# Flag sums first on TensorE, part copies behind four counts, and a reordered end, in a top-k cross-attention and expert FFN kernel

## The diff under test

In the loop TensorE does the flag sums (`marks`) ahead of the value products (`values_of`) and adds the parts after three weight steps; ScalarE copies the second half's parts after four counts of round 0 where it was after two, and writes the heads out after three exponentials. At the end the output bias is added by TensorE, as a product of a row of ones with the bias row, where GpSimd added it to the input rows; VectorE normalizes ahead of ordering group 30; ScalarE counts ahead of copying the normalized transposes; the flags of the last group are summed and fetched earlier.

```diff
-        bob = sb("bob", [P, D])
+        bob = sb("bob", [1, D])
+        row1 = sb("row1", [1, P])
...
             pool.memset(c_half, -0.5)
-            for h in range(B):
-                pool.tensor_tensor(xb[h].rearrange("p (n d) -> p n d", n=QT),
-                                   xb[h].rearrange("p (n d) -> p n d", n=QT),
-                                   bob[:].unsqueeze(1).broadcast_to([P, QT, D]), ALU.add).then_inc(s_exb, 1)
             third_step(g, 0)
...
             for s in range(1, NG):
                 counts(s - 1, 0, 0)
+                counts(s - 1, 0, 1)
                 if s >= 4:
                     copy_parts(s - 4, 1)
-                counts(s - 1, 0, 1)
                 counts(s - 1, 1, 0)
-                if s >= 4:
-                    heads_out(s - 4, 1)
                 counts(s - 1, 1, 1)
                 if s >= 3:
                     exps(s - 3, 0, 3)
+                if s >= 4:
+                    heads_out(s - 4, 1)
                 counts(s - 1, 2, 0)
...
             exps(g - 2, 6, 9)
+            counts(g, 3, 0)
             for b in range(B - 1):
                 normed_T(b)
-            counts(g, 3, 0)
             exps(g - 2, 9, 12)
...
             def project(h):
                 pe.wait_ge(s_hc, h + 1)
                 for t in range(QT):
-                    mm = pe.matmul(ps_chain(h)[:, t * P:t * P + P], ecnT[h][:, t * P:t * P + P], wo[:],
-                                   start=True, stop=True)
+                    pe.matmul(ps_chain(h)[:, t * P:t * P + P], ecnT[h][:, t * P:t * P + P], wo[:],
+                              start=True, stop=False)
+                    mm = pe.matmul(ps_chain(h)[:, t * P:t * P + P], row1[:], bob[:],
+                                   start=False, stop=True)
                 mm.then_inc(s_wo, 1)
...
             for s in range(NG):
+                if s >= 3:
+                    marks(s - 3)
                 if s >= 4:
                     values_of(s - 4, 1)
+                if s >= 3:
+                    exps(s - 3, 0, 3)
+                if s >= 4:
                     add_parts(s - 4, 1)
-                if s >= 3:
-                    marks(s - 3)
-                    exps(s - 3, 0, 3)
                 scores(s, 1)
...
             exps(g - 1, 12, 14)
+            marks(g)
             up_pair(0, 3)
             values_of(g - 1, 1)
             mask(1, 0)
             add_parts(g - 1, 1)
 
-            marks(g)
             bias(1)
...
             candidates(3)
-            order(g - 1)
             for b in range(B - 1):
                 norm(b)
+            order(g - 1)
...
             order(g)
 
-            tokens(1, 0)
             fetch(g)
             verify(g)
             for k in range(G):
                 mask(g, k)
+            tokens(1, 0)
```

More of the change, by code:

```diff
@@ L299, in build @@
         s_epb = sem("s_epb")
-        s_exb = sem("s_exb")
         s_hn = sem("s_hn")
@@ L433, in _ @@
                 sp.dma_start(dst[:, :], src).then_inc(s_const, 16)
-            sp.dma_start(bob[:], bo.rearrange("(a d) -> a d", a=1).broadcast_to([P, D])).then_inc(s_const, 16)
+            sp.dma_start(bob[:], bo.rearrange("(a d) -> a d", a=1)).then_inc(s_const, 16)
             for b in range(B):
@@ L502, in _ @@
             pool.memset(ones[:], 1.0)
+            pool.memset(row1[:], 1.0)
             pool.memset(eps5[:], 1e-5)
@@ L809, in _ @@
             counts(g, 0, 0)
+            counts(g, 0, 1)
             copy_parts(g - 3, 1)
-            counts(g, 0, 1)
             counts(g, 1, 0)
-            heads_out(g - 3, 1)
             counts(g, 1, 1)
             exps(g - 2, 0, 3)
+            heads_out(g - 3, 1)
             for b in range(B - 1):
@@ L1141, in _ @@
             g = NG - 1
+            marks(g - 2)
             values_of(g - 3, 1)
+            exps(g - 2, 0, 3)
             add_parts(g - 3, 1)
-            marks(g - 2)
-            exps(g - 2, 0, 3)
             for b in range(B - 1):
@@ L1474, in residual @@
             def residual(h):
-                dve.wait_ge(s_exb, h + 1)
+                dve.wait_ge(s_ex, 16 * B)
                 dve.wait_ge(s_wo, h + 1)
```

## The computation

```python
# x (4, 256, 128), ctx (4, 1601, 128), 16 heads of 8, top 800 of 1601 keys
def xattn(q, k, v, Wq, bq, Wk, bk, Wv, bv, Wo, bo):
    ...
    scores = jnp.einsum('bhqd,bhkd->bhqk', Q, K) / math.sqrt(d_k)
    topk_scores, topk_idx = jax.lax.top_k(scores, topk)
    sm = jax.nn.softmax(topk_scores, axis=-1)
    attn = jnp.zeros_like(scores).at[b_idx, h_idx, q_idx, topk_idx].set(sm)
    ctx = jnp.einsum('bhqk,bhkd->bhqd', attn, V)
    ...
    return ctx @ Wo.T + bo

def ffn(hidden, Wr, W1, b1, Wo, bo, gamma, beta):   # 8 experts, top 1
    expert_idx = jnp.argmax(jax.nn.softmax(x @ Wr.T, axis=-1), axis=-1)
    for e in range(E):
        mask = (expert_idx == e)[:, None].astype(x.dtype)
        inter = inter + mask * jax.nn.gelu(x @ W1[e] + b1[e], approximate=False)
    y = inter @ Wo + bo + x
    return layernorm(y) * gamma + beta

x = x + xattn(layernorm(x), ctx, ctx, ...)
x = x + ffn(layernorm(x), ...)
```

## Baseline

| | |
|---|---|
| median of 3 runs | 1351.95 us (1351.92 to 1352.85) |
| profiled execution | 1354.38 us, its span 1352.6 us |
| VectorE busy | 1134.2 us (84%) |
| ScalarE busy | 1098.4 us (81%) |
| TensorE busy (matmuls) | 933.3 us (69%) |
| GpSimd busy | 751.4 us (56%) |

### One profiled run, no edit

One profiled execution on the slowest core, in us unless ns is written; L12 is line 12 of the kernel. 1 busy time (PEld: TensorE's weight loads), 2 busy tenths in 40 slices (PEclk: granted clock), 3 DMA queues, 4 the chain that ended last, 5 costly groups with the idle time before them and its releaser, 6 DMA issues.

```text
span 1352.6 us, 21992 instructions
## 1 busy us (share of the span) xinstructions
PE 933.3 (69%) x6024; PEld 556.6 (41%) x6024; DVE 1134.2 (84%) x3239; ACT 1098.4 (81%) x1661; POOL 751.4 (56%) x2111
## 2 busy tenths in 40 slices
PE   5852277777777777777777777726677777659897
PEld 4630133334433444333333334413333333336676
DVE  3756989999999999999999999979999999968123
ACT  2328899999999999999999999958999999963410
POOL 3005756666666666666666666655666666670102
PEclk9965556555555555666666666656666666667898
DMA  4730111011111111111111111101111111300000
GB/s 135 219 125 12 16 17 17 17 17 17 18 17 17 17 18 17 17 18 17 17 17 17 17 15 14 16 8 17 17 18 17 17 17 18 64 18 9 7 1 16
DMA packets 74152, 37.42 MB, mean 28 GB/s; under 512 B 44668, under 2 KB 67344, under 8 KB 74008
## 3 DMA queue, kind: packets, MB, share of 16 engines
q1 hardware_dynamic: 74008, 35.84, 13.9%
HBM read 27.95 MB, written 7.87 MB: 26 GB/s over the span
## 4 chain that ended last, share of the span: by engine, by line
ACT 26%; issue 20%; POOLq 20%; POOL 13%; PE 10%; DVE 8%; DVEq 1%; SPq 1%; DMA 0%; ACTq 0%
ACT signs L727 20%; POOLq L532 5%; ACT arena L738 5%; POOLq L547 4%; POOL trial L569 4%; PE ps L982 3%; PE ps L1086 3%; POOL trial L541 2%; POOLq L534 2%; POOL f_u L589 2%; POOL gain L554 2%; POOLq L566 2%; POOLq L572 1%; PE ps L922 1%; POOLq L530 1%
## 5 line engine op out<-in xcount | busy, mean ns | idle before, releaser
L727 ACT ACTIVATE signs<-arena,trial 128x1601 int8<-128x1601 f32 x512 | 829.9, 1630 | 39.9 <-POOL trial L596 29.1
L964 PE MATMUL ps<-qst,kst 74*128 74x256 bf16 (+1 forms) x832 | 302.0, 374 | 191.4 <-DVE drop L1569 125.3
L967 PE MATMUL ps<-ident_b,drop 128*128 128x128 bf16 (+1 forms) x1664 | 305.7, 286 | 0.0
L1366 DVE MAX8 cand<-y 128x8 f32<-128x228 f32 (+1 forms) x896 | 279.7, 384 | 10.1
L541 POOL TENSOR_SCALAR trial<-sgn,nunit,base 128x1 f32<-128x1 f32 x128 | 90.4, 718 | 299.5 <-ACT signs L727 299.5
L1542 DVE TENSOR_SCALAR_CACHE_REDUCE arena<-ps,shift 128x1601 f32<-128x1601 f32 x128 | 240.1, 1876 | 19.9 <-PE ps L1014 13.3
L738 ACT ACTIVATE arena<-ps 128x512 f32<-128x512 f32 (+1 forms) x448 | 220.2, 561 | 41.5 <-PE ps L967 41.3
L1014 PE MATMUL ps<-kst,qst 72*128 72x512 bf16 (+1 forms) x512 | 192.8, 529 | 88.5 <-DVE arena L1542 85.1
L1360 DVE SCALAR_TENSOR_TENSOR y<-arena,trial 128x1601 f32<-128x1601 f32 x128 | 241.2, 1884 | 10.4 <-ACT signs L727 8.1
L967 PEld LDWEIGHTS ps<-ident_b,drop 128*128 128x128 bf16 (+1 forms) x1664 | 223.2, 134 | 39.9
L982 PE MATMUL ps<-arena,V_all 128*9 128x256 f32 (+1 forms) x1664 | 211.0, 603 | 31.2 <-ACT heads_q L753 27.6
(11 more groups left out here) (188 smaller groups left out, 1150.4 us busy)
## 6 DMA issues: line engine op xcount, KB each, us to landing
kst<-k_parts SPq DMA_DIRECT2D x192, 75.0 KB
k_parts<-arena SPq DMA_DIRECT2D x12, 400.2 KB, 4.4
arena<-in_ctxT SPq DMA_DIRECT2D x4, 800.5 KB
arena<-in_ctx SPq DMA_DIRECT2D x4, 768.0 KB
qst<-q_parts SPq DMA_DIRECT2D x192, 12.0 KB
q_parts<-arena SPq DMA_DIRECT2D x36, 64.0 KB, 1.6
qst<-tops SPq DMA_DIRECT2D x128, 0.5 KB
V_all<-in_W SPq DMA_DIRECT2D x1, 1536.0 KB
```

The source lines that it names most:

```text
L727: act.activation(signs[:, k, :], S_at(g, k), ACT.Sign, bias=trial[:, col(t)], scale=-1.0, accum_out=sgn[r % 2][:, col(t)]).then_inc(s_cnt[ ...
L964: pe.matmul(ps_x(x)[0:m, q:q + L], kst[0:3 * PART + 2, n % HR, c * P:c * P + m], qst[0:3 * PART + 2, n % HR, :], start=True, stop=False)
L967: mm = pe.matmul(ps_x(x)[0:m, q + t * P:q + t * P + P], drop[h * QT + t][:, c * P:c * P + m], ident_b[:], start=False, stop=(t == QT - 1))
L1366: dve.max(cand[:, k, 8 * i:8 * i + 8], y[k % 2][:, i * SEG:e])
```

## On the chip

Change in run time: -1.1%.

The changed kernel takes 1335.87 us (median of 4 runs, 1334.97 to 1337.25) where the kernel before takes 1351.93 us (four runs): a ratio of 0.9885, 95% interval 0.9869 to 0.99. The forecast was 1328 us in a range of 1315 to 1342 us. The profiled execution took 1334.97 us, with a span of 1333.2 us against 1352.6 us.

A forecast was written before the change was run, and what follows sets the result against it. The prediction took a ring of ScalarE and GpSimd to pace the loop, with ScalarE's own work and VectorE just under it. Loop savings of 17 us (16 to 20) and 7 us at the end gave 1352 - 17 - 7 = 1328 us, range 1315 to 1342.

The forecast's parts named there:

- the ring of ScalarE and GpSimd: In the loop: ScalarE's counts and GpSimd's steps wait on each other and pace a pass of 34.1 us.
- the ring should shrink by 0.7 us, to 33.4 us: In the loop: moving the part copy behind four counts takes its 0.42 us wait and about 0.3 us length off.
- the other two limits: In the loop: ScalarE's own work, about 33.0 us a pass, and VectorE's pass, about 33.4 us with flag sums first.
- the 7 us: At the end: saving taken from VectorE's 6.0 us wait for the bias and ScalarE's 12.8 us for normalized transposes.
- TensorE's bias products are short: At the end: adding the output bias on TensorE costs little, with the norms some 6 us earlier.
- The collisions that the forecast feared: In the loop: GpSimd's steps stretch beside VectorE's mask writes; one more costs 1.5 us a pass, 1368 us; slower 0.05.

## Looking back

### Why the prediction was right, and which of its steps missed

The direction and the range held: 1335.87 us against a forecast of 1328, range 1315 to 1342. The sum was too large by 8 us. The traces of the kernels before and after lie 19.4 us apart. By the copy of each group's first part sums, which comes once a pass, the end behind the 29th copy gave 2.3 us where 7 were forecast, the loop from the first copy to the 29th 14.6 us where 17 were, and 2.5 us came ahead of the first copy, where none were. The remaining 3.3 us is scatter: the two traced executions lie further apart than the medians.

**The main cause of the gain: the part copy left ScalarE's critical stretch, which the early flag sums made possible.** The forecast said that the copy, by its wait and by its own length, holds up the counts that GpSimd's steps need by 0.7 us a pass. The waits of the traces agree: between 300 and 850 us ScalarE's waits for GpSimd's third trial point fell from 12.8 to 0.7 us, and the copy's waits from 5.7 us to none. With the copy alone put back behind two counts the kernel took 1360.39 us, which is slower than before the change; with the flag sums alone put back, and the copy left late, it took 1440.35 us, as VectorE then waited 4.0 us a pass for the flags. Neither half of the loop's edit is a gain by itself, though both of these kernels have the new end; together they are one. That the ring of ScalarE and GpSimd was the limit before is read from the waits alone: with either half put back another wait is the limit, and no run tests the ring by itself.

**What missed in the loop: the step "the ring should shrink by 0.7 us, to 33.4 us", with "the other two limits" just under it.** The ring is ScalarE and GpSimd, each waiting once a pass for what the other does. The forecast set beside it ScalarE's own work and VectorE, and left TensorE out. 15 of 26 passes still last 34.1 us after the change, and the 26 together shrank by 13.3 us where 16 to 20 were forecast for 29, which is 14 to 18 for 26. That the mean came so near is in part luck, as the passes did not shrink alike: about 9.5 us come from ten short ones, 1.5 from the 15, and 2.3 from the one with VectorE's branch for a flagged tile. In those 15 passes ScalarE waits 0.84 to 1.02 us for weight steps that stand behind 3.6 us of value products on TensorE. Exchanging the two on TensorE took the kernel to 1325.66 us and the 26 passes to 887.7 us, 20.7 us less than before the change: what the forecast had put on the loop was there to be had, and TensorE's order held 7.3 us of it back.

**Why that wait is new.** Before the change TensorE's granted clock was 0.63 to 0.69 in the last 8 us ahead of the copy of the first part sums, in every pass; in the pass shown here the weight steps ran at 2.4 GHz (the third number from the end of a window's row is the granted clock) and followed each other by 0.23 us a product group:

```profile
701.95 0.28 PE L964 MATMUL ps<-qst,kst 74*128 74x256 bf16 x1
702.18 0.27 PE L964 MATMUL ps<-qst,kst 74*128 74x256 bf16 x1
...
702.00:704.00 2.00, 1.47 (x19) 1.22 (x18) 1.79 (x11) 2.00 (x5) 1.51 (x6) 1.00 0.00 0
```

After it, in the passes of 34.1 us, the clock is 0.50 throughout, that is 1.2 GHz, and the groups follow by 0.43 us:

```profile
659.74 0.42 PE L961 MATMUL ps<-qst,kst 74*128 74x256 bf16 x1
660.17 0.42 PE L961 MATMUL ps<-qst,kst 74*128 74x256 bf16 x1
```

The passes of the changed kernel sort by it: where the stretch had a clock of 0.58 or more they last 32.7 to 33.7 us. That clock and wait go together is shown; that the clock alone makes the wait was not tried by itself, and with the weight steps first the wait stays away at a clock of 0.50 too. What in the new order keeps the clock from rising is open.

**The end: the 7 us were right for their stage and were then partly spent.** The normalization came 6.5 us earlier relative to the start of its stage, which goes from the output projection to the last of the routing: at 1208.86 us, 16.9 us into it, before, and at 1185.42 us, 10.4 us into it, now.

```profile
1208.86 2.35 DVE L1485 TENSOR_SCALAR arena<-arena 128x128 f32<-128x128 f32 x6
...
1185.42 0.86 DVE L1486 TENSOR_SCALAR arena<-arena 128x128 f32<-128x128 f32 x3 [1.01 <-POOL arena L633]
```

The stage shrank by 6.8 us. But two steps of the forecast fail here. The first is that 7 us of the stage would last to the end: the stages behind it, where TensorE is busy for 94% or more, grew by 1.6 and 2.8 us, so that the traces leave 2.3 us. The second is "TensorE's bias products are short": on one row they take as long as the full ones, as this timeline of the changed kernel shows:

```profile
1173.41 0.80 PE L1027 MATMUL ps<-wo,arena 128*128 128x128 f32 x2
1174.14 0.79 PE L1029 MATMUL ps<-bob,row 1*128 1x128 f32 x2
```

L1027 is the output projection and L1029 the bias; the three early batches hold TensorE for 8.6 us (1172.03 to 1180.65). Before the change their projection alone took 2.87 us, at the same granted clock of 0.50:

```profile
1189.98 2.87 PE L1030 MATMUL ps<-wo,arena 128*128 128x128 f32 x12
```

So as many bias products, each behind a product of the projection, made the stretch three times as long and not twice; why they slow each other is open. VectorE's wait of 6.0 us for GpSimd's addition did not go: in its place stand 7.5 us (4.66, 1.21 and 1.59) for TensorE, of which 1.65 passed before TensorE began the projection. What came earlier did not come from the bias; by the traces it came from the ordering put behind the norms, which had stood ahead of them for 5.4 us (1203.32 to 1208.74). No run tried the bias or the ordering by itself. The Trainium skill ("TensorE: Matmul & The Clock Gate", section "Why this matters for your kernels") says that a single product over 32 rows takes the time of one over 128; this trace agrees for one row, with 0.79 against 0.80 us for two. With the whole end put back and the new loop kept the kernel took 1341.99 us, 6.1 us more between the medians and 2.7 us between the ends of the two traces; the two ratios' intervals overlap.

**The collisions that the forecast feared grew by less than it feared and cost little.** As before the change, one of the two pairs of GpSimd's first-step instructions in the pass shown stands beside VectorE's mask writes (here 636.36 to 638.38 us), and takes 2.32 us where the other takes 0.66 us:

```profile
636.27 2.32 POOL L542 TENSOR_SCALAR trial<-sgn,nunit,base 128x1 f32<-128x1 f32 x2 [2.97 <-ACT signs L724]
639.48 0.66 POOL L542 TENSOR_SCALAR trial<-sgn,nunit,base 128x1 f32<-128x1 f32 x2 [0.90 <-ACT signs L724]
```

The Trainium skill ("SBUF — State Buffer", section "SBUF: two separate sides") tells of one pair of ports that a VectorE instruction in a mode that uses two ports, or one of GpSimd, holds for its whole length while the other is blocked. The trace agrees: the pair ends at 638.59 us, 0.2 us behind the mask writes. All first-step instructions together took 106.4 us after the change and 90.4 us before, 0.5 us more a pass where the forecast feared 1.5. GpSimd's busy time rose from 751.4 to 805.1 us, but ScalarE hardly waits for it any more, so it lies off the path.

The start, 2.5 us less by the first copy and 3.8 us by the third, was not forecast. It is not the new end's: with the loop's edits alone the third copy came at 253.0 us, earlier still. No run tried it by itself.

### What to carry to other kernels

When a wait is taken out of a loop in which several engines are busy for nine tenths of the time, list every engine that the pacing one also waits on, with its slack at the slower clock, and not only those that it waits on now: here the next one, on TensorE, kept back 7.3 of 20.7 us. An order change on one engine (flags first) can be worthless or harmful by itself and still be what makes another (a later copy) pay, so the two are to be tested apart. And price a bias product of one row on TensorE as a whole product at least: here six of them beside six products of the projection made 8.6 us out of 2.87.

### What was not expected of the hardware

The same instructions in the same loop settle into different rhythms. The changed kernel has passes of 32.7 us at a clock of 0.67 to 0.71 in their last 8 us, drifts over three or four passes to 34.1 us at 0.50, and stays there for up to eleven passes; the kernel before kept 0.63 to 0.69 and 33.9 to 34.6 us, but for the pass with the branch. The new loop with the old end did as the changed kernel did: 18 of its 26 passes lasted 34.1 us, each with 0.50. The windows show a pass of 34.1 us and one of 32.7 us after the change (length, busy us and number of instructions for TensorE, its weight loads, VectorE, ScalarE and GpSimd, then granted clock, DMA share and GB/s):

```profile
594.40:628.50 34.10, 26.34 (x164) 15.03 (x164) 32.48 (x93) 33.24 (x51) 24.63 (x63) 0.50 0.12 17
...
730.77:763.50 32.73, 24.72 (x164) 14.26 (x164) 31.47 (x92) 32.73 (x52) 23.91 (x65) 0.54 0.12 17
```

and 34 us of the loop of the kernel before:

```profile
602.00:636.00 34.00, 24.56 (x164) 13.57 (x164) 32.32 (x93) 32.91 (x51) 22.06 (x65) 0.60 0.13 17
```

The number of matmuls is the same in all three, 164, and they are the longer busy the lower the clock is.
